# Spreading the row-maximum pairs of an attention kernel over its half-steps, and queueing one set of rows before a block of loads

**Profiler page.** One profiled execution on the slowest core, in us unless ns is written; L12 is line 12 of the kernel. 1 busy time (PEld: TensorE's weight loads), 2 busy tenths in 40 slices (PEclk: granted clock), 3 DMA queues, 4 the chain that ended last, 5 costly groups with the idle time before them and its releaser, 6 DMA issues. The chain is left out here.

```text
span 1960.2 us, 36600 instructions
## 1 busy us (share of the span) xinstructions
PE 1693.0 (86%) x11809; PEld 601.8 (31%) x11809; DVE 1083.8 (55%) x2557; ACT 1230.1 (63%) x1457; POOL 337.4 (17%) x479
## 2 busy tenths in 40 slices
PE   7986469989898999988989888988989874999998
PEld 4554112222222222222212222222222213565555
DVE  4774566655566566555656555665656502545432
ACT  3553318877787778778868777887778871211221
POOL 4332401112111011110102111011111112211100
PEclk9998559999999999899989999999899996999999
DMA  5764412021110111101111110101102004223000
GB/s 174 215 206 139 160 70 90 34 76 46 70 72 36 65 41 54 72 31 72 43 66 44 53 72 33 71 37 55 65 35 67 18 9 163 70 79 105 20 21 22
DMA packets 97412, 140.76 MB, mean 72 GB/s; under 512 B 8144, under 2 KB 66320, under 8 KB 95152
## 3 DMA queue, kind: packets, MB, share of 16 engines
q1 hardware_dynamic: 96000, 135.08, 20.2%
q0 software_dynamic: 624, 2.75, 0.4%
q10 hardware_dynamic: 576, 0.28, 0.1%
HBM read 81.96 MB, written 55.61 MB: 70 GB/s over the span
## 5 line engine op out<-in xcount | busy, mean ns | idle before, releaser
L1145 ACT ACTIVATE prob<-ex 128x1024 f32<-128x1024 f32 (+1 forms) x1152 | 1061.5, 977 | 315.8 <-PE ex L973 234.1
L1164 DVE TENSOR_REDUCE mp<-mx 128x1 f32<-128x512 f32 x768 | 492.3, 686 | 321.4 <-PE mx L1008 302.2
L1062 PE MATMUL pv<-prob,va 128*32 128x512 f32 (+3 forms) x5120 | 594.0, 556 | 0.5 <-POOL prob L945 0.5
L945 POOL TENSOR_SCALAR_AFFINE_SELECT prob<-prob 128x256 f32<-128x256 f32 (+1 forms) x384 | 187.1, 487 | 1172.9 <-ACT prob L1145 1169.2
L979 PE MATMUL ex<-dq,dk 34*128 34x512 bf16 (+7 forms) x2560 | 356.1, 360 | 23.2 <-ACT prob L1145 19.9
L1008 PE MATMUL mx<-dk,dq 64*128 64x512 bf16 (+3 forms) x1280 | 276.0, 370 | 68.8 <-DVE mp L1161 35.3
L1161 DVE CUSTOM_DVE_ANT_0 dull<-mx,mask_qk 128x128 f32<-128x128 f32 (+3 forms) x512 | 232.9, 489 | 140.1 <-PE mx L1008 137.7
L973 PE MATMUL ex<-gq,gk 38*128 38x512 bf16 (+3 forms) x1280 | 227.3, 367 | 65.3 <-DMA dq<-mrow 40.3
L973 PEld LDWEIGHTS ex<-gq,gk 38*128 38x128 bf16 x1280 | 57.9, 94 | 483.8 <-ACT prob L1145 367.6
L1062 PEld LDWEIGHTS pv<-prob,va 128*32 128x32 f32 x5120 | 117.0, 111 | 252.3 <-issue 218.3
L1495 ACT ACTIVATE sg<-pg 128x512 f32<-128x512 f32 x48 | 28.7, 597 | 245.8 <-PE pg L1435 240.2
(11 more groups left out here) (98 smaller groups left out, 905.4 us busy)
## 6 DMA issues: line engine op xcount, KB each, us to landing
values<-vn SPq DMA_DIRECT2D x32, 512.0 KB, 5.2
va<-values SPq DMA_DIRECT2D x16, 1024.0 KB, 13.6
raw<-on SPq DMA_DIRECT2D x64, 256.0 KB
parts_dot<-sp SPq DMA_DIRECT2D x32, 384.0 KB, 5.0
dq<-parts_dot SPq DMA_DIRECT2D x96, 128.0 KB
dk<-parts_dot SPq DMA_DIRECT2D x96, 128.0 KB
att<-raw SPq DMA_DIRECT2D x32, 256.0 KB
rr<-rden SPq DMA_DIRECT2D x32, 256.0 KB
```

What stands on the lines that cost most here:

```text
L945: g.affine_select(out=cut, in_=cut, compare_op=ALU.is_ge, fill=0.0, base=0, pattern=[[0, nb], [1, P]], channel_multiplier=-1).then_inc(mas ...
L1062: last = pe.matmul(pv[blk * VW:(blk + 1) * VW, CH - w:CH], sets[which]["v"][:, kb, blk * VW:(blk + 1) * VW], prob[UNIT_AT[s, j, kind] % NP ...
L1145: act.activation(prob[n % NPROB][:, :].rearrange("p (b c) -> p b c", b=2)[:, :, 0:w], ex[:, n % 2, :].rearrange("p (b c) -> p b c", b=2)[: ...
L1164: return v.tensor_reduce(out=to, in_=source, axis=AX.X, op=ALU.max)
```

**Old kernel.**

| what | value |
|---|---|
| median of three runs | 1957.65 us |
| the profiled execution | 1961.9 us, span 1960.2 us |
| PE busy | 1693.0 us (86%) |
| ACT busy | 1230.1 us (63%) |
| DVE busy | 1083.8 us (55%) |
| POOL busy | 337.4 us (17%) |
| PE, ACT, DVE busy in 700 to 1040 us | 304.88, 266.26, 202.46 of 340 us |
| granted TensorE clock in 700 to 1040 us | 0.95 |

**Computes.**

```python
std_logits = jnp.einsum('bhqd,bhkd->bhqk', q, k) * scale
geo_logits = jnp.einsum('bqhi,bkhi->bhqk', read_lines, J_write) * inc_scale.reshape(1, H, 1, 1)
std_attn = jax.nn.softmax(jnp.where(mask, neg, std_logits), axis=-1)
geo_attn = jax.nn.softmax(jnp.where(mask, neg, geo_logits), axis=-1)
std_out = jnp.einsum('bhqk,bhkd->bqhd', std_attn, v).reshape(B, T, D)
geo_out = jnp.einsum('bhqk,bkhd->bqhd', geo_attn, geo_v).reshape(B, T, D)
combined = (1.0 - gate) * std_out + gate * geo_out
x = layernorm(x + combined @ out_w + out_b)
x = layernorm(x + (silu(x @ wg.T) * (x @ wu.T)) @ wd.T)
```

**Modification.** Two things are changed. `max_places` deals the pairs out anew: no half-step has three pairs; most have one, and six have two (5, 13, 16, 24, 27, 32). Of these, TensorE issues the first between geometric and dot scores as before and the second behind the dot scores. The pairs, their number and the half-steps of the turns stay. And SyncE queues the LATE rows, and the store of quarter 1, ahead of the loads 6 to 11 instead of behind them.

```diff
--- before.py
+++ after.py
@@ -136,16 +136,19 @@
     def fulls(qt):
         return [[by[qb, k0]] for qb in range(TT * qt, TT * qt + TT) for k0 in range(0, CH * qt, CH)]
 
-    early = [cuts(0, 0, 1, 2), cuts(0, 3)] + fulls(1) + [cuts(1, 3)] + fulls(2)[0:2] + [cuts(1, 2), cuts(2, 2)]
-    early += fulls(2)[2:] + [cuts(2, 3), cuts(1, 0, 1), cuts(2, 0, 1)]
-    late = [cuts(3, 0, 1, 2)] + fulls(3) + [cuts(3, 3)]
+    early = [f for qt in (1, 2) for f in fulls(qt)] + [cuts(qt, 3) for qt in (0, 1, 2)] + [cuts(2, 1)]
+    late = fulls(3)
+    both = {13: cuts(0, 0, 2), 16: cuts(1, 0, 2), 24: cuts(2, 0, 2), 27: cuts(0, 1) + cuts(1, 1),
+            32: cuts(3, 0, 2), 5: cuts(3, 1, 3)}
     out = [[] for _ in range(NPV)]
     for part, mine in ((EARLY, early), (LATE, late)):
-        at = [h % NPV for h in range(TURN[1 - part] + 1, TURN[1 - part] + NPV) if h % NPV != TURN[part]][:len(mine)]
-        for h, us in zip(at, mine):
-            out[h] = us
-        assert len(at) == len(mine) and (TURN[part] - at[-1]) % NPV == 1
-        assert sorted(u for us in mine for u in us) == PART_TILES[part]
+        at = [h % NPV for h in range(TURN[1 - part] + 1, TURN[1 - part] + NPV) if h % NPV != TURN[part]]
+        at = at[:next(n for n, h in enumerate(at) if (TURN[part] - h) % NPV == 1) + 1]
+        mine = mine[:]
+        for h in at:
+            out[h] = both[h] if h in both else mine.pop(0)
+        assert not mine
+        assert sorted(u for h in at for u in out[h]) == PART_TILES[part]
     return out
 
 
@@ -856,6 +859,8 @@
                         q.wait_ge(ex_ready, it * NEX)
                 load(range(0, 6))
                 store(it, 0)
+                rows(it, LATE, sets[it % NSET])
+                store(it, 1)
                 load(range(6, 12))
                 if it == 0:
 
@@ -867,8 +872,6 @@
                     for i in range(2):
                         q.wait_ge(on_st[i], it * NQT // 2 * 16)
                     load_den(q, raw, gates, 0, late)
-                rows(it, LATE, sets[it % NSET])
-                store(it, 1)
                 load(range(12, 18))
                 if more:
                     if it:
@@ -1081,9 +1084,12 @@
                     to = at if h < LEAD else nxt
                     scores(it, which, s, j, GEO, head)
                     if to:
-                        for u in MAX_IN[h]:
+                        for u in MAX_IN[h][:1]:
                             max_pair(it, to, u)
                     scores(it, which, s, j, DOT, head)
+                    if to:
+                        for u in MAX_IN[h][1:]:
+                            max_pair(it, to, u)
                     if to and h in TURN:
                         turn(it, to, TURN.index(h))
                     earlier(j)
```

**Forecast.** In attention, TensorE and ScalarE were taken as almost equally loaded, so TensorE's hold-ups are paid in full. Row waits of 40.3 us plus VectorE waits of 50.1 us made 90.4; 1957.65 less that is 1867.3, said as 1868 us, between 1845 and 1895.

**Effect.** Faster: a run takes 4.5% less time than it did.

The changed kernel takes 1867.74 us (median of four runs, 1866.2 to 1872.21) against 1957.7 us: a ratio of 0.9549, with a 95% interval of 0.9528 to 0.957. That is some 90 us less.

The account below looks back on a forecast made before the run.

Parts of the forecast that it names:

- The 50.1 us of waits for VectorE: Attention stage: TensorE's waits for VectorE at bunched maxima, 33.0 + 17.1 us, expected to come back nearly whole.
- the loss to ScalarE's own pace: Short half-steps of attention: some of the 50.1 us regained would be lost again to ScalarE's pace; no size given.
- The wait for the rows: Attention: TensorE waits for rows queued behind six loads, 14 times, 40.3 us in all; should vanish whole.
- some 17 us earlier: SyncE's queue: with rows ahead of the loads, they are issued from about 883 us, some 17 us earlier.
- The loads pushed back are wanted only an item later: DMA queue: the key and query loads that the rows overtake are not needed until the next item; no cost counted.
- A little more: TensorE's matmuls run slower for a while after each long stall, so a little more is won; no size given.
- 40.3 + 50.1 us: Attention: gains from the row waits and the waits for VectorE, added to 90.4 us.
- At most one pair ahead of the dot scores, and the second has a bank free: Attention half-steps: spreading the maxima leaves one pair ahead; the second finds a bank free once the dot scores are through.
- Three pairs outrun the three banks: Between geometric and dot scores, three pairs outrun three PSUM banks; TensorE waits for VectorE, dot scores come late; 50.1 us.
- The way to the slower side: Overtaken loads delay the next item's first rows, 8 us in 14 items, 112 us: about 1979 us; slower given 0.03.

**Why the prediction was right in its time, and wrong in some of its terms.**

**The main cause.** Attention goes over 16 items of two heads each, and an item over 36 half-steps. The kernel is faster because TensorE, which sets the pace of this stage together with ScalarE, stands still far less: for the row maxima, which reach rows of the query operands by DMA and came late, and for the PSUM banks that VectorE reads; and because without those stands its clock stays up. Over 15 of the 16 items the time fell by 93.2 us: TensorE was idle 52.4 us less and was busy 40.8 us less with the same matmuls. In the same stretch its waits for VectorE's reductions fell by 46.0 us and those for rows by 27.5 us; against this stand one new wait of 15.7 us, for the loads of the denominators, and 3.0 us more of waiting for ScalarE. With the queue order alone the kernel took 1922.87 us, with the new places alone 1933.15 us, and with both 1867.74 us: by the ratios to the kernel before, 30, 22 and 88 us of 1957.7 us.

**The total was right.** 1868 us was forecast, from 90.4 us of waits, and 1867.74 measured. That the two are equal is luck: the terms below missed in both directions, and their errors cancelled. The 50.1 us of waits for VectorE came back nearly whole, 46.0 us, and the loss to ScalarE's own pace, to which the forecast gave no number, was 3.0 us.

**The wait for the rows: right in mechanism, its size misread.** I took 40.3 us in 14 waits as one wait per item. The first of them, 9.0 us, stands ahead of the very first item, where no reordering reaches it; it is still there, 9.3 us. The thirteen in the items were 31.3 us, and some 4 us of waiting for rows, in three early items, remain besides the first. A group's total was read without looking where its members lie. Nor were the thirteen alike: nine of them took 1.81 to 5.66 us and made 29.4 us, the other four took 0.29 to 0.63 us. And "some 17 us earlier" set the first row transfer of the new order against the last of the old. In the item whose rows I had read, the last one went out 17.0 us after VectorE had finished them; now it goes out 6.4 us after (840.84 against 834.46 us), so some 11 us earlier, which is still more than the longest of the waits.

**"The loads pushed back are wanted only an item later": this step failed.** It holds for the keys and queries. But the same queue carries, in a single item, the first of the second sequence, the loads of the softmax denominators of the first sequence, which VectorE needs in that very item. They went out later, VectorE stood 14.05 us for them, and TensorE, then out of banks, 15.73 us. Before, VectorE had stood 6.43 us for them. With these loads moved ahead of the rows that item took 76.81 us instead of 92.74 us, and the kernel 1855.01 us. The stall came with the queue order alone too (VectorE stood 13.5 us), so the even stream has no part in it.

**"A little more" for slow matmuls: the term that was mis-sized.** I added nothing for it, and it was 40.8 us over 15 items. In the kernel before, TensorE stood 2.74 us for rows; these are the stretches before, during and after (same columns as the item lines):

```profile
891.00:907.00 16.00, 16.00 (x142) 3.62 (x138) 9.74 (x21) 14.95 (x17) 1.83 (x5) 1.00 0.13 54
907.00:911.00 4.00, 1.26 (x16) 0.48 (x10) 0.10 (x2) 0.34 (x1) 1.07 (x2) 1.00 0.27 64
911.00:914.00 3.00, 3.00 (x26) 1.03 (x26) 1.80 (x3) 1.96 (x3) 0.00 (x0) 0.55 0.85 335
914.00:918.00 4.00, 3.48 (x26) 0.88 (x24) 2.75 (x5) 3.86 (x4) 0.00 (x0) 0.91 0.13 53
```

The granted clock was full until TensorE stood, and in the 3 us behind the stand it was 0.55, nearly all at the lower of its two levels (1.2 of 2.4 GHz). Here is what that did to the matmuls, in TensorE's timeline of the kernel before:

```profile
913.25 0.61 PE L973 MATMUL ex<-gq,gk 38*128 38x512 bf16 x2
913.65 0.64 PE L1008 MATMUL mx<-dk,dq 64*128 64x512 bf16 x2
...
917.64 0.39 PE L973 MATMUL ex<-gq,gk 38*128 38x512 bf16 x2
917.87 0.38 PE L1008 MATMUL mx<-dk,dq 64*128 64x512 bf16 x2
```

The same pair of matmuls holds the array 0.40 us at the one level and 0.23 us at the other. The Trainium skill, page "TensorE: Matmul & The Clock Gate", section "HAM oscillation — how this bites in real kernels", says that a loop in which a wait for DMA lets the clock fall pays for it in every turn and not once. This trace agrees in part. The six of the 15 items before that had a granted clock of 0.94 or less all waited for rows, 2.54 to 5.66 us at one time; but two more items that waited 2.74 and 3.09 us had 0.98. After the change one item has 0.94 or less, the one with the denominators. In the items at a granted clock of 1.00 the busy time fell only from 72.2 to 71.8 us in the mean, so that some 35 of the 40.8 us lie in the items at lower clocks, an estimate from the two sets of items. How much belongs to which stall was not separated.

**The sum itself: the terms do not add.** I wrote 40.3 + 50.1 us as if each half gave its part alone. Alone they gave 30 and 22 us by the ratios, together 88. The new places alone did free TensorE from VectorE, down to 6.7 us of waits, but the time was spent again at the rows: the thirteen waits for them grew from 31.3 to 54.2 us, since the rows land when the queue has sent them, however early TensorE arrives. By the medians the whole exceeds its halves by 36 us. In the profiled executions, over the 15 items, it does so by 27.8 us (93.2 against 38.1 and 27.3 us): 18.6 us of TensorE's idle time, which the longer wait for the rows, 22.9 us, covers, and 9.2 us of its busy time, which goes with the clock: that busy time fell by 40.8 us with both, by 23.4 us with the queue order alone (to 1101.32 us) and by 8.2 us with the new places alone (to 1116.54 us). And the queue order, alone or with the places, pays for the denominators out of its own gain (ScalarE idled 15.48 us there with the queue order alone).

**"At most one pair ahead of the dot scores, and the second has a bank free": right, and both halves of it count.** A pair is two tiles of scores that VectorE reduces to row maxima; the change leaves one or two in a half-step. With both pairs ahead of the dot scores the kernel took 1903.99 us, 36 us more than the changed one, of which 36.0 us of waits for VectorE show directly. With the bunched places kept, three pairs in a half-step, the surplus behind the dot scores and the queue in its new order, it took 1907.3 us, by its ratio 37 us more.

**"Three pairs outrun the three banks": not the whole of the 50.1 us.** In the kernel before, in four late items, VectorE was idle for 4.00 to 4.13 us in a half-step with one pair, waiting for nothing that the profile shows, and TensorE waited for it 1.84 to 1.98 us, 7.6 us together. These idle times stayed with the queue order alone (16.5 us of VectorE's) and with the bunched places and the surplus behind the dot scores (17.3 us); with the new places none is over 0.6 us. So the new places took them away too, in half-steps that are not bunched; by what way is open.

**The way to the slower side** was that the rows of the next item land late behind the displaced loads, 8 us in each of 14 items. Only three waits, of 0.35 to 1.92 us, are of that kind.

**What to carry to other kernels.**

When transfers change places on a queue, list everything that is overtaken, the blocks that run in a single turn of the loop too, and give each its own deadline: here one block in one of 16 items took back 16 us in the profiled executions. A producer's stall and a landing time that the queue sets, on the same path, do not add: here, removing the first alone lengthened the wait at the other from 31.3 to 54.2 us. Where an engine stands for some us in each turn, price the slow work behind the stand too, by comparing the same turn at a high and at a low granted clock.

**What was not expected of the hardware.**

Short stands cost more by the clock than I had thought. Among items with the same 646 matmuls, in the kernel before, TensorE's busy time was 72.53 us at a granted clock of 1.00 and 79.30 us at 0.90, and the item took 79.34 and 88.31 us. With the old places and the surplus behind the dot scores the last six of the 15 items had a granted clock of 0.96 to 0.99 and took 78.25 to 81.11 us, against 75.24 to 78.21 us after the change. Each of the six had one stand of 1.54 to 2.54 us with the lower clock right behind it: in four it was the wait for VectorE of 2.08 to 2.37 us. But not each such stand is followed by the lower clock: stands of 2.58 and 2.25 us in two earlier items of that kernel left it at 1.00. What tells the one from the other is open.
